# Graph network layer pair: where the second pair of slot comparisons stands in VectorE's order

**Trace summary.** The page is one execution under the profiler, slowest core; times in us unless marked ns, Lnnn a source line. Parts: engine busy times, 40 slices in busy tenths (PEclk is TensorE's granted clock), DMA queues, the critical chain, the costliest instruction groups (busy, mean ns, idle before and its releaser), DMA issues.

```text
span 1443.3 us, 34020 instructions
## 1 busy us (share of the span) xinstructions
PE 1105.7 (77%) x11188; PEld 684.5 (47%) x11188; DVE 1046.6 (73%) x2639; ACT 817.8 (57%) x1429; POOL 948.1 (66%) x960
## 2 busy tenths in 40 slices
PE   4997107888888889888898208888888888887885
PEld 1343003444444444444444106666666666665663
DVE  9877904777777777777777647776777767777776
ACT  1775004444455555554555027877777877777773
POOL 4000677766677777776777767777777777777772
PEclk9999999888999999999999559999999999999998
DMA  7600084545455555555554111111111111111110
GB/s 249 111 1 1 13 187 100 104 88 91 94 106 101 102 104 100 106 103 98 106 102 79 24 20 13 13 13 12 13 13 13 13 12 13 13 13 12 13 13 15
DMA packets 213534, 86.57 MB, mean 60 GB/s; under 512 B 188386, under 2 KB 204013, under 8 KB 213318
## 3 DMA queue, kind: packets, MB, share of 16 engines
q0 software_dynamic: 36912, 45.90, 18.9%
q1 hardware_dynamic: 176203, 39.49, 13.7%
q10 hardware_dynamic: 386, 0.83, 0.2%
HBM read 67.01 MB, written 19.13 MB: 60 GB/s over the span
## 4 chain that ended last, share of the span: by engine, by line
POOL 37%; PE 21%; DVE 20%; issue 18%; DMA 1%; DVEq 1%; ACT 0%; ACTq 0%; POOLq 0%; SPq 0%
POOL gx L649 30%; PE ps L777 8%; DVE sumT L1234 3%; DVE yT L1212 3%; PE ps L785 3%; PE ps L767 3%; DVE z L1207 3%; DVE yr L1218 2%; DVE prod L1223 2%; POOL fill_tab L608 2%; POOL arena L640 2%; POOL arena L635 2%; DVE arena L1131 2%; POOL arena L614 2%; PE ps L761 2%
## 5 line engine op out<-in xcount | busy, mean ns | idle before, releaser
L852 PE MATMUL ps<-arena 128*128 128x272 bf16 (+2 forms) x3744 | 475.7, 286 | 147.0 <-DVE arena L1332 146.9
L649 POOL DMA_INDIRECT gx<-x_tab,idx_dst x416 | 433.3, 1041 | 140.3 <-issue 132.1
L625 POOL DMA_INDIRECT gx<-src_tab,sidx x416 | 397.3, 955 | 164.5 <-issue 102.6
L852 PEld LDWEIGHTS ps<-arena 128*128 128x128 bf16 x3744 | 355.8, 98 | 267.5 <-DVE arena L1332 183.0
L1332 DVE TENSOR_TENSOR arena<-arena 128x1020 bf16<-128x1020 bf16 x416 | 284.5, 685 | 0.0
L1207 DVE TENSOR_TENSOR z<-ps,xsT 128x512 f32<-128x512 f32 x416 | 275.1, 682 | 12.1 <-issue 8.2
L955 ACT ACTIVATE arena<-iota_k,arena 128x384 bf16<-128x384 f32 x416 | 230.1, 600 | 3.7 <-PE ps L852 3.6
L958 ACT ACTIVATE arena<-arena,ones 128x1536 bf16<-128x1536 bf16 x104 | 163.9, 1576 | 3.4
L1349 DVE TENSOR_TENSOR arena<-gx,w_all 128x136 f32<-128x136 f32 x104 | 31.3, 301 | 157.6 <-DMA gx<-x_tab,idx_dst 157.6
L777 PE MATMUL ps<-z,base_w 128*32 128x128 f32 x3328 | 131.9, 307 | 4.5 <-DVE z L1207 0.9
L761 PE MATMUL ps<-compT,rep 48*128 48x512 bf16 x416 | 133.5, 403 | 0.0
(11 more groups left out here) (242 smaller groups left out, 1366.7 us busy)
## 6 DMA issues: line engine op xcount, KB each, us to landing
types_b<-type_tab SPq DMA_DIRECT2D x104, 86.0 KB
fill_tab<-arena SPq DMA_DIRECT2D x8, 832.0 KB, 9.4
gx<-src_tab,sidx POOLq DMA_INDIRECT x416
fill<-fill_tab SPq DMA_DIRECT2D x104, 64.0 KB, 2.1
scan_tab<-sum_rows SPq DMA_DIRECT2D x104, 64.0 KB
gx<-x_tab,idx_dst POOLq DMA_INDIRECT x416
keep_all<-keep_tab SPq DMA_DIRECT2D x4, 768.0 KB, 18.4
src_tab<-x_sb SPq DMA_DIRECT2D x4, 400.0 KB, 10.2
```

Of the source, the lines that this page charges most:

```text
L625: g.indirect_dma_start(gx[b][:, c % STREAMS, :], None, src_tab, bass.IndirectOffsetOnAxis(sidx[:, c:c + 1], 0)).then_inc(gathered[b], 16)
L649: g.indirect_dma_start(g1[b][:, c % GC, :], None, x1_tab, bass.IndirectOffsetOnAxis(idx_dst[:, c:c + 1], 0)).then_inc(gathered1[b], 16)
L852: m = te.matmul(sums[h], row_hot[b][:, j, h * P:(h + 1) * P], spread[b][:, j, a, 0:cols], start=False, stop=True, skip_group_check=True)
```

**Starting point.**

| what | before |
|---|---|
| profiled execution, its own time | 1445.35 us |
| its span | 1443.3 us |
| mean granted TensorE clock | 0.944 |
| busy share PE / DVE / ACT / POOL | 77% / 73% / 57% / 66% |
| chain that ended last, by engine | POOL 37%, PE 21%, DVE 20%, issue 18% |
| of it the gathers L649 | 30% |
| spread L1332, mean of one | 685 ns |
| slot comparison L1341, mean of one | 304 ns |
| multiply by weights L1349, idle before 104 of them | 157.6 us, of which 157.6 us for the gather's DMA |

**Computes.**

```python
def _L1_gnn_ref(u, weights, edge_index):
    row, col = (edge_index[0], edge_index[1])
    diff = u[col] - u[row]
    weighted_diff = weights[:, None] * diff
    laplacian = jax.ops.segment_sum(weighted_diff, row, num_segments=u.shape[0])
    return laplacian
edge_index = jnp.stack([src, dst])
x = _layernorm(x + _L0_gnn_ref(x, ..., src, dst, edge_type_86), axis=-1)
x = _layernorm(x + _L1_gnn_ref(x, edge_weight, edge_index), axis=-1)
```

**Patch.** In a group's turn on VectorE the two slot comparisons of chunks 2 and 3 (of the new group) stood between the spreads of chunks 2 and 3 (of the group before). Now the spread of chunk 3 comes first, and the two comparisons follow it. The instructions and their semaphores are the same.

```diff
                 if old:
                     spread_wx(t - 1, 1 - b, 2)
+                    spread_wx(t - 1, 1 - b, 3)
                 if new:
                     slot_one_hots(t, b, (2, 3))
-                if old:
-                    spread_wx(t - 1, 1 - b, 3)
-                if new:
                     ve.wait_ge(term2_ready1, t + 1)
                     v.tensor_tensor(wx_terms[b][:, :, 2, :], wx_rest[b][:, :, :], wx_terms[b][:, :, 1, :], ALU.subtract
                                     ).then_inc(wx_terms_ready1, 1)
```

**After the run.** The edit cost 2.4% of the run time.

The changed kernel took 1482.4 us (median of 4 runs, 1478.05 to 1483.47) against 1448.41 us; the ratio is 1.024, with a 95% interval of 1.0218 to 1.0262. It is slower by 34 us, where 34 us less was forecast.

What follows compares the result with a forecast made beforehand. Stage 2 was taken to be bound by GpSimd's issuing of the gathers. Each of 104 groups was to shrink by 0.32 to 0.35 us, so 1449.6 minus 34.5 gave 1415 us, range 1408 to 1442 us.

Steps and rivals of the forecast that it cites:

- What bounds stage 2: Stage 2: GpSimd issues gathers one after another, 0.30 us between; VectorE waits for rows; TensorE needs 4.6 of about 5.3 us.
- Semaphores and the length of the gathers: VectorE in stage 2: by semaphores alone the swap changes nothing; gathers are unequal, three of 0.94 us, the fourth 1.26 us.
- the position among the four chunks: Fourth gather of a stage 2 group: if long by its position, nothing changes; within 0.2% had chance 0.13.
- The step that failed: Fourth gather in stage 2: its excess, 1.26 against 0.94 us, read as the second pair of comparisons holding GpSimd up.
- the spreads costing nothing: VectorE's spreads in stage 2: claimed to cost the gathers nothing, like the first pair of comparisons.
- The one that the prediction called free: First pair of comparisons in a group: from 0.24 us before the next gather's start to 0.29 us behind, costing nothing.
- The term that followed from it: Stage 2: each group shrinks by 0.32 to 0.35 us, over 104 groups 33 to 36 us.
- The rival: Moved pair straddles two stage 2 gathers and holds both, costing 0.52 instead of 0.32 us: 1470 us; slower had chance 0.07.

**Why the prediction was wrong.**

**The main cause.** The change put the spreads of chunks 2 and 3 back to back on VectorE. GpSimd's gather of a group's fourth chunk starts while the first of them runs, and it ends 0.90 us after a handover, that is, after VectorE starts a next instruction. With a comparison behind the spread this was always the first handover (the gather then took 1.1 to 1.5 us). With a second spread behind, 38 of 104 such gathers were held through that spread too, and took 1.87 to 1.93 us. GpSimd issues the gathers of stage 2 one after another and sets its pace, so they lengthened it from 565.3 to 589.5 us. With nothing added to the changed kernel but a memset of one column between the two spreads, it took 1446.95 us, as fast as before the change (1448 us).

**What bounds stage 2.** This was said to be GpSimd's issuing of gathers, with VectorE waiting for their rows and TensorE needing 4.6 us of a group's 5.3 us (the mean is 565.3 / 104 = 5.4 us). It was right: the 24 us by which the gathers' own time grew in the first profile reappear in full between first and last gather, and the idle time between them stayed at 132 us.

**Semaphores and the length of the gathers.** The prediction said that semaphores alone would make the swap worth nothing, and that the unequal length of the gathers decides. This was right as well. So was the reading that VectorE, and not the position among the four chunks, makes the fourth gather long: the six fourth gathers of the kernel before that didn't start inside a spread took 0.94 to 0.95 us, and with the comparisons moved behind the last subtraction the mean rose from 1.28 to 1.66 us.

**The step that failed.** The fourth gather took 1.26 us where the others took 0.94 us, and the prediction says "I read the excess as the comparisons holding GpSimd up", with the spreads costing nothing. It is the other way round for this gather: the spread that runs when it starts holds it, and the handover to the comparisons is where it gets in. In the kernel before, comparisons followed that spread directly, so "the gather ends 0.39 us after the pair" and "the gather ends 0.90 us after the spread gives way to the pair" were the same statement (the pair takes 0.52 us), and the rows used couldn't tell them apart. That the spreads cost nothing was said beside rows that show no spread, and fits those that fell in the middle of a gather. The costly one, at 1104.26 us, had begun 0.24 us ahead of the gather from 1104.50 us. The wider trace of the kernel before had the answer: a gather that started inside another spread took 1.89 us and ended 0.90 us after the next comparison began, though a subtraction and a further spread lay between.

Comparisons hold GpSimd up as well, but only one that is already running when a gather starts, and for no more than the rest of it: 35 gathers of a group's third chunk took 0.96 to 1.05 us for this. The one that the prediction called free (0.94 us) had started 0.02 us into a comparison.

**The term that followed from it.** The forecast took off 0.32 to 0.35 us for each group, 34.5 us in all. In its place 38 fourth gathers missed a handover and lasted 0.60 us longer, which makes 22.8 us by this account, of the 24.2 us measured. It is not an exact sum: all fourth gathers together grew by 18.6 us (the mean from 1.275 to 1.454 us, 104 times), since those that got in were shorter on average than before; those of the first chunk grew by 3.4 us and those of the second by 2.6 us. Hundredths of a microsecond matter here: of the fourth gathers that started 0.19 to 0.37 us ahead of the handover one of 55 missed it, of those that started 0.38 to 0.44 us ahead 37 of 41 did.

**The rival.** A slower end was priced at 1470 us: the moved pair of comparisons straddles two gathers and holds both. It had about the right size for a wrong reason, which is luck. With the pair moved back by another 0.21 us, behind the last subtraction, the held gathers grew by the same 0.21 us, and the kernel took 1488.89 us; with the pair where the change had put it and a memset between the spreads, none was held.

**What the account leaves open.** The first measurement gave 34 us. Its profile, with a span 37.4 us longer, has 24.2 us in stage 2 and 13.2 us ahead of it, where TensorE's clock was lower from 276 to 396 us. A second measurement of the same two kernels gave 23 us (1470.95 us, ratio 1.0154), and its profiles have 22.9 us in stage 2 and 2 us ahead of it. The stage 2 part is the change's and repeats; the rest came together with a lower clock in stage 1, and why that was lower is not shown. Why a handover to a second spread is missed from some starts and not from others stays open too.

**The rule on shared reads.** The Trainium skill, page "SBUF — State Buffer", section "Who interferes with whom", says that a VectorE instruction with two SBUF inputs contends with a GpSimd instruction that reads SBUF. The runs agree, if the gather reads its indices there at its start: one that began 0.36 us before a spread ended took 1.26 us instead of 0.94 us. The same section takes a DMA issued by GpSimd to be undisturbed by tensor_tensor; there this case differs, with 38 such gathers of 1.87 to 1.93 us under two of them in a row.

**What to carry to other kernels.**

Where GpSimd's indirect DMAs set the pace, look in the timeline at which VectorE instruction is running when each of them starts, and not only at the one that runs when it ends; subtract the start of each following VectorE instruction from the gather's end, until one difference stays the same over many groups. Don't let long instructions with two SBUF inputs follow one another there: put something else between them, as the comparisons did here, or even an otherwise useless memset of 0.06 us, with which the gathers of stage 2 took 562.9 us instead of 586.4 to 589.5 us. When two causes stand next to each other in every row of a trace, look for the rare row in which they come apart before building a sum on one of them.

**What the runs showed of the hardware.**

- An indirect gather of 128 rows took 0.94 to 0.95 us when it started with VectorE idle. When it started inside a spread, it ended 0.90 us after a handover of VectorE: the first one in all 98 fourth gathers of the kernel before, where a comparison came next. Where the next instruction had two inputs (spread, subtraction), it could miss that handover and the ones behind it, and then ended 0.90 us after the next comparison began: 1.89 us with a subtraction and one spread to outlast, 2.49 us with a second spread, 2.70 us with a further subtraction.
- A comparison holds a gather too, for its own rest: 35 that started 0.06 to 0.15 us before a comparison gave way took 0.96 to 1.05 us.
- Between two back-to-back spreads a gather does get in, but not from every start: 54 of 55 that started 0.19 to 0.37 us ahead of the handover did, and 4 of 41 that started 0.38 to 0.44 us ahead. Two that started 0.58 and 0.59 us ahead got in. With a comparison in that place 67 of 67 in the same 0.38 to 0.44 us got in, with a memset 25 of 25. What makes this border isn't shown.
- Where the gather had got in between the spreads, the pair of comparisons that met its end took 0.57 to 0.59 us instead of 0.52 us, in all but one of 60 cases. With the comparisons behind the last subtraction, where such a gather ends 0.09 us into the pair, the pair took 0.51 to 0.54 us. So a gather can lengthen a comparison, but doesn't always.
- The effect repeats: two profiled executions of the changed kernel, of 1482.83 and 1468.61 us, each had 38 held gathers, 23 of them in the same groups.
